# Cross-attention block on eight cores: third range turned earlier, a three-pass output projection, and shifted rows and low parts

## The chip, the cores and the metric

The kernel runs on the 8 cores of one Trainium2 chip, one launch, the same program on each core with 4 of the 32 batch entries. The time is the device time of the slowest core in microseconds. A profile is taken of one execution, on the slowest of its cores.

## What is computed

Two layers, all in float32, for x of 32 x 56 x 256 and a context of 32 x 1500 x 128. Shortened:

```python
# layer 0: gated cross-attention over all 1500 keys, no mask
mem = ctx @ W_mem.T
p = softmax(x @ mem.T / 16)
c = p @ mem
gate = sigmoid(concat(x, c) @ W_gate.T + b_gate)
x = rmsnorm(x + gate * c) * norm_w
# layer 1: 16 heads of 64, masked, then a feed-forward layer
q = layernorm(x, ln_q) @ Wq * 64**-0.5
k, v = split(ctx @ Wkv)
o = softmax(where(mask, q @ k.T, finfo.min)) @ v
x = x + tanh(attn_gate) * (o @ Wo)
x = x + tanh(ff_gate) * (gelu(layernorm(x, ln_ff) @ W1) @ W2)
```

The mask is true only for some of the last 375 keys of an entry, so the second attention falls on those alone as long as each entry has one; the kernel tests that at run time and takes the usual path (`fast`) or a general one.

## The kernel before

A core holds 4 batch entries (`NB`), as two halves (`HALVES`) of `J` = 2 entries. One entry has 56 rows, padded to 64, so that a half fills 128 partitions. Each engine has its own instruction list, written out by hand; semaphores order them, and each engine takes its list strictly in order. SyncE's queue issues nearly all loads in one order, at the start.

**Prologue, layer 0.** TensorE warms up with matmuls on a constant tile (`warm_up`, `WARM`; `keep_busy` does the same in holes). The context of half 0 arrives in three ranges of 500 keys per entry, keys on partitions, and TensorE turns it (`turn(c)`, line 920) into banks 3 and 4; VectorE and ScalarE copy the two entries out (`turned_in`). `gate_weights` (line 909) folds the memory projection into the gate's weights, when `gate_w` has arrived. `scores0` (line 935) makes the scores of a range, each range has its own maximum (line 621) and exponent (line 392), `probs0_T` (line 945) turns the probabilities, and `contexts0` (line 967) makes contexts of each range, which VectorE merges. `gate_rows` (line 978) and `gate_bias` (line 984) add x's part and the bias to the gate's sum; `projections0` (lines 995, 996) ends it. VectorE's `fuse` follows, then the norm: `moments`, `stats` on GpSimd, `hat` on VectorE, `rows1` (two transposes, line 1000), the scale and shift of the two turned tiles (`rows_in`, VectorE the first, line 705, ScalarE the second, line 427), `queries1` (line 1013) and `absorb` (line 1026), which multiplies each head's queries with its key weights. The results are split into a rounded high part (`queries_hi`, ScalarE, line 447) and a low part (`queries_lo`, VectorE, line 717), and the semaphore `v_q` counts the low parts: four for each half.

**Loop, layer 1.** 28 tiles of 128 query rows, 7 for each entry; tiles 0 to 13 are half 0, from 14 on half 1. In loop step n TensorE makes `score_tile(n + 4)` (three rounded matmuls, high x high, high x low, low x high, lines 1040 to 1042), then `probs_T(n + 1)` (three transposes, line 1051), then, at the end of a group of 2 or 3 tiles, `attend` (lines 1064 to 1066), then what is listed for that step. ScalarE: `probs_hi(n)` (line 459), listed work, `exp_tile(n + 3)` (line 452), outputs of a group (line 464). VectorE: reciprocal and normalise of tile n + 2 (lines 731, 736), `probs_lo(n)` (line 742), listed work, `masked(n + 4)` (line 725). A score needs the masking two tiles ahead, and

```python
pe.wait_ge(v_q, 4 * h + (2 if k < 3 else 4))
if n >= 2:
    pe.wait_ge(v_s, n - 1)
```

The rest of half 1's layer 0 and its first norm are listed at steps -3 to 12 of this loop, and half 0's value products (`values`, line 1080), output projection (`attention_out`, line 1088, plain float32), second layernorm and first hidden group at steps 15 to 26. GpSimd makes the low parts of keys and values (lines 295, 301), the mask's bias and the norms' roots.

**Tail (`last_stage`).** Half 1's projection, half 0's and half 1's hidden layer (`hidden`, line 1104) and output (`feed_forward_out`, line 1112), the second layernorm of half 1 (`rows2`), `results` on VectorE, and the stores.

Of the kernel before, what the change touches and what calls it, by code (L numbers as in the profile page):

```python
# [17 lines left out]
def xattn_kernel(nc, xt_wmem, gate_w, gate_rows_in, gate_bias_in, rows, ctxt_in, ctx_in, mask, mask_last, wq_in_d, wkt_in_d, wv_in_d, wo_in_d, w1_in_d,  # L18
# [30 lines left out]
    WARM = 8  # L49
# [4 lines left out]
    with ExitStack() as stack:  # L54
# [8 lines left out]
        def sem(name):  # L63
# [29 lines left out]

        ctx = sb("ctx", [128, HALVES, 3, J, 4, E])
# [29 lines left out]
        q_lo = sb("q_lo", [128, NB, NQ], f32r)  # L124
        vT = sb("vT", [128, HALVES, HP, J, SP])
# [6 lines left out]
        ones = sb("ones", [1, 128])  # L132
        warm = yd[:, 0, 0:128]
# [29 lines left out]
        PARTB = (3, 4, 6)  # L163
        SB, TBANK, OB = (0, 1), 2, 5
        QB = ((1, 2), (7, 6))
# [3 lines left out]
        W1B, YB = ((6, 7), (4, 5)), (6, 0)  # L169
# [5 lines left out]
        ctx_arrived = [[sem(f"ctx_arrived{h}{c}") for c in range(3)] for h in range(HALVES)]  # L175
        bias_in, pe_cT, v_cT, a_cTj = [sem(n) for n in ("bias_in", "pe_cT", "v_cT", "a_cTj")]
        a_w3, v_ws, v_wr, v_part = [sem(n) for n in ("a_w3", "v_ws", "v_wr", "v_part")]
# [13 lines left out]
            sem(n) for n in ("v_t1", "v_fused", "v_g", "a_ssq", "v_bns", "v_bn")]  # L191
        p_w, p_r2, p_rstd, v_hat, v_x1 = [sem(n) for n in ("p_w", "p_r2", "p_rstd", "v_hat", "v_x1")]
# [30 lines left out]
        def turned(c, j):  # L223
            return ps[:, 3 + j, 0:BANK0]
# [12 lines left out]
        def _(sp):  # L237
# [11 lines left out]
            load_ctx(0, 0)  # L249
# [29 lines left out]
        def _(pool):  # L279
# [24 lines left out]
            def stats(h):  # L304
# [5 lines left out]
                pool.wait_ge(p_w, 4 * h + 1)  # L310
                pool.wait_ge(v_bn, h + 1)
                g.tensor_tensor(u, w, mv[:, h, 1:2], ALU.add).then_inc(p_w, 1)
                pool.wait_ge(p_w, 4 * h + 2)
                g.tensor_tensor(r2, u, neg_half[:, :], ALU.pow).then_inc(p_r2, 1)
                g.tensor_scalar(v, ssq[:, h:h + 1], 1.0 / D, EPS0, ALU.mult, ALU.add).then_inc(p_w, 2)
                pool.wait_ge(p_w, 4 * h + 4)
                g.tensor_tensor(rstd, v, neg_half[:, :], ALU.pow).then_inc(p_rstd, 1)

            def stats2(h):
                u, r3 = [small[:, h, k:k + 1] for k in (5, 6)]  # L320
                pool.wait_ge(v_bn2, h + 1)
                g.tensor_scalar(u, mv[:, HALVES + h, 1:2], EPS1, None, ALU.add).then_inc(p_step, 1)  # L322
                pool.wait_ge(p_step, 2 + h)
                g.tensor_tensor(r3, u, neg_half[:, :], ALU.pow).then_inc(p_r3, 1)
# [23 lines left out]

            context_lo(0)
# [20 lines left out]
        def _(act):  # L370
# [44 lines left out]
            def gate(h):  # L415
                act.wait_ge(pe_z, h + 1)
                nc.scalar.activation(ya[:, h, :], ps[:, 7, 0:D], ACT.Tanh, scale=0.5).then_inc(a_t, 1)
# [12 lines left out]
            def rows_in(h):  # L430
                act.wait_ge(pe_hatT, h + 1)
# [35 lines left out]
            def values_in(h, k):  # L467
# [3 lines left out]
                    vT[:, h, 4 * k:4 * k + 4, :, 0:S],  # L471
                    ps[:, VB[h][k], 0:4 * T].rearrange("p (k j s) -> p k j s", k=4, j=J), ACT.Copy).then_inc(a_v, 1)

            def rows2_in(h):
                act.wait_ge(pe_hatT2, h + 1)
# [4 lines left out]
            def hidden_in(h):  # L480
                for k in range(2):
                    act.wait_ge(pe_h, 2 * h + k + 1)
                    nc.scalar.activation(
# [18 lines left out]
            def fast():  # L502

                for n in range(1 - LEAD, TILES):
# [6 lines left out]
                    elif n == 3:  # L512
                        squares(1)
                        rows_in(1)
# [5 lines left out]
                    elif n == 12:  # L520
                        queries_hi(1, 1)
                    elif n == 18:
                        values_in(0, 0)
                        values_in(0, 1)
                    elif n == 25:
                        rows2_in(0)
# [4 lines left out]
                values_in(1, 0)  # L531
                outputs_in(len(GROUPS) - 1)

            def general_path():
# [8 lines left out]
                values_in(0, 0)  # L543
                values_in(0, 1)
                rows2_in(0)
                general_attention(1)
                values_in(1, 0)

            def last_stage():
                values_in(1, 1)  # L550
                hidden_in(0)
                rows2_in(1)
                hidden_in(1)
# [3 lines left out]
            nc.scalar.activation(first_exp[:, :], ones[:, 0:1], ACT.Exp)  # L557
            act.wait_ge(v_flag, 1)
# [3 lines left out]
            turned_in(1)  # L562
            probs0_in(0, 0)
            turned_in(2)
# [19 lines left out]
            with act.If(general == 0):  # L584
                fast()
                last_stage()
            with act.Else():
                general_path()
                last_stage()

        @block.vector
        def _(dve):
# [71 lines left out]
            def contexts0_in(h):  # L664
                dve.wait_ge(v_rs0, h + 1)
                dve.wait_ge(pe_c0, 4)
                v.tensor_scalar(c0[:, h, :], ps[:, 6, 0:E], rsum0[:, h:h + 1], None, ALU.mult).then_inc(v_c0, 1)

            def contexts0_T_in(h):
                dve.wait_ge(pe_c0T, h + 1)  # L670
                v.tensor_copy(c0T[:, h, :], ps[:, 6, 0:128]).then_inc(v_c0T, 1)

            def fuse(h):
# [3 lines left out]
                v.scalar_tensor_tensor(out=ya[:, h, :], in0=ya[:, h, :], scalar=1.0, in1=ps[:, 6, 0:D],  # L677
# [8 lines left out]
            def moments(src, h, layer, mid, done):  # L686
# [3 lines left out]
                v.bn_aggr(mv[:, k, :], bst[:, k, :]).then_inc(done, 1)  # L690

# [16 lines left out]
            def rows_in(h):  # L708
                dve.wait_ge(pe_hatT, h + 1)
# [4 lines left out]
            def queries_lo(h, k):  # L714
                for r in range(2):
# [28 lines left out]

            def residual(h):
# [14 lines left out]
            def rows2_in(h):  # L760
                dve.wait_ge(pe_hatT2, h + 1)
# [28 lines left out]
            def fast():  # L790
                for n in range(-LEAD, TILES):
# [11 lines left out]
                    elif n == 3:  # L803
                        hat(1)
                        rms(1)
# [11 lines left out]
                    if n + LEAD < TILES:  # L817
                        masked(n + LEAD)

# [15 lines left out]
            def last_stage():  # L835
                residual(1)
                hat2(1)
                results(0)
# [491 lines left out]
```

## Time and profile before

| | |
|---|---|
| time, median of 3 runs | 121.87 us (121.76 to 122.12) |
| the profiled execution, its own time | 121.73 us |
| its span, slowest core (7) | 119.9 us |
| spans of the 8 cores | 118.2 to 119.9 us |
| granted TensorE clock, all cores | 1.0 |
| busy, TensorE / VectorE / ScalarE / GpSimd | 111.6 / 71.0 / 60.9 / 19.6 us |
| HBM read | 11.57 MB |

The span runs from the first to the last instruction of one core; the time of an execution has 1.8 us more. A matmul's end is modelled, so busy times of neighbours overlap; the distance from one start to the next is the better measure of what one costs. A float32 matmul is stored as two records; a transpose or a rounded (float32r) matmul as one. "Idle before" in brackets names what released an engine.

### The profile page before, as it was taken

To read this page: it belongs to the slowest core of one execution; us is meant where nothing else is said; L and a number is where in the kernel's file an instruction comes from. 1 tells how busy PE (TensorE), PEld (TensorE's weight loads), DVE (VectorE), ACT (ScalarE), POOL (GpSimd) and SP (SyncE) were. 2 spreads that over 40 slices of the span, in tenths; PEclk is the share of its full clock that TensorE was granted. 3 is DMA by queue.
4 is the path that set the end of the run, shared out by engine and by line. 5 is a ranking of instruction groups with operands and counts; after the bars stand their busy time and mean duration, and the time that the engine had idled before them with its cause. 6 is when DMAs were issued, how large, how long until landed. Compare 5 with 4: busy or idle time off the path is not lost.

```text
span 119.9 us, 2322 instructions; the slowest of 8 cores (118.2 to 119.9 us)
## 1 busy us (share of the span) xinstructions
PE 111.6 (93%) x832; PEld 95.7 (80%) x832; DVE 71.0 (59%) x212; ACT 60.9 (51%) x153; POOL 19.6 (16%) x31
## 2 busy tenths in 40 slices
PE   6989799999999999799998999999999999997990
PEld 6854558448997778699988989999998897986980
DVE  0525367458087899987689899957869510033001
ACT  4001785124962956096696877669386521901210
POOL 3000052349970420500000000000002000020000
DMA  3799999999895000000460000000000000001001
GB/s 125 183 282 297 335 299 342 336 246 268 288 307 213 5 0 0 0 5 0 107 243 5 0 0 3 0 5 0 0 0 0 0 5 0 0 0 47 11 8 46
DMA packets 3346, 12.03 MB, mean 100 GB/s; under 512 B 381, under 2 KB 770, under 8 KB 2946
## 3 DMA queue, kind: packets, MB, share of 16 engines
q1 hardware_dynamic: 3320, 11.83, 32.0%
q8 instruction: 8, 0.13, 0.5%
q14 instruction: 8, 0.07, 0.2%
q10 hardware_dynamic: 10, 0.00, 0.0%
HBM read 11.57 MB, written 0.26 MB: 99 GB/s over the span
## 4 chain that ended last, share of the span: by engine, by line
PE 61%; DVE 19%; DMA 6%; issue 6%; ACT 3%; SPq 1%; POOL 1%; DVEq 1%; ACTq 0%; POOLq 0%
PE ps L1104 6%; PE ps L1013 6%; DMA pack<-in_gate_w 6%; PE ps L1112 6%; PE ps L1051 5%; PE ps L1088 4%; PE ps L1040 4%; PE ps L1064 3%; DVE ctxT L725 3%; PE ps L1080 3%; PE ps L1066 3%; PE ps L1065 3%; DVE q_lo L717 3%; PE ps L967 2%; PE ps L1042 2%
## 5 line engine op out<-in xcount | busy, mean ns | idle before, releaser
L452 ACT ACTIVATE ctxT<-ctxT,cmin 128x375 f32<-128x375 f32 x28 | 17.0, 607 | 5.2 <-DVE cmin L725 4.8
L742 DVE TENSOR_TENSOR pT_lo<-ps,pT_hi 125x384 fp32r<-125x384 f32 x28 | 15.5, 552 | 4.8 <-ACT pT_hi L459 4.6
L725 DVE CUSTOM_DVE_ANT_0 ctxT<-ps,mbias 128x375 f32<-128x375 f32 x28 | 15.1, 541 | 2.0 <-PE ps L1042 1.2
L459 ACT ACTIVATE pT_hi<-ps 125x384 fp32r<-125x384 f32 x28 | 13.6, 485 | 3.0 <-PE ps L1051 3.0
L1051 PE MATMUL ps<-ident,ctxT 128*125 128x128 f32 x84 | 13.8, 274 | 0.1
L1051 PEld LDWEIGHTS ps<-ident,ctxT 128*125 128x125 f32 x84 | 12.7, 186 | 0.8 <-DVE ctxT L736 0.7
L736 DVE TENSOR_SCALAR ctxT<-ctxT,rsum 128x375 f32<-128x375 f32 x28 | 12.6, 450 | 1.0
L1040 PE MATMUL ps<-cT_hi,q_hi 128*128 128x376 f32 x28 | 11.5, 412 | 0.8 <-DVE cmin L725 0.7
L1064 PE MATMUL ps<-pT_hi,cn_hi 125*128 125x256 f32 (+1 forms) x36 | 11.8, 328 | 0.0
L1065 PE MATMUL ps<-pT_lo,cn_hi 125*128 125x256 f32 (+1 forms) x36 | 10.8, 300 | 0.0
L1066 PE MATMUL ps<-pT_hi,cn_lo 125*128 125x256 f32 (+1 forms) x36 | 10.8, 300 | 0.0
L322 POOL TENSOR_SCALAR small<-mv 128x1 f32<-128x1 f32 x2 | 0.5, 228 | 55.4 <-DVE mv L690 55.4
L1042 PE MATMUL ps<-cT_hi,q_lo 128*128 128x376 f32 x28 | 9.3, 334 | 0.0
L1041 PE MATMUL ps<-cT_lo,q_hi 128*128 128x376 f32 x28 | 9.3, 333 | 0.0
L464 ACT ACTIVATE oT<-ps 128x256 f32<-128x256 f32 (+1 forms) x12 | 5.0, 419 | 8.3 <-PE ps L1066 8.2
L1104 PE MATMUL ps<-ffT,w_shared 128*128 128x112 f32 x64 | 7.8, 277 | 0.7 <-DVE ffT L705 0.7
L1104 PEld LDWEIGHTS ps<-ffT,w_shared 128*128 128x128 f32 x64 | 7.4, 192 | 1.1 <-issue 0.9
L1013 PE MATMUL ps<-lnT,w_shared 128*128 128x112 f32 x64 | 7.7, 276 | 0.2 <-ACT lnT L427 0.2
L1013 PEld LDWEIGHTS ps<-lnT,w_shared 128*128 128x128 f32 x64 | 7.4, 192 | 0.3 <-issue 0.3
L1088 PE MATMUL ps<-wo,vT 128*128 128x256 f32 x32 | 7.6, 380 | 0.0
L1112 PE MATMUL ps<-ctxT,vT 128*128 128x256 f32 x32 | 7.2, 380 | 0.0
L1064 PEld LDWEIGHTS ps<-pT_hi,cn_hi 125*128 125x128 f32 x36 | 6.8, 188 | 0.3 <-issue 0.2
(121 smaller groups left out, 207.8 us busy)
## 6 DMA issues: line engine op xcount, KB each, us to landing
ctx<-in_ctx SPq DMA_DIRECT2D x6, 512.0 KB, 14.4
ctxT<-in_ctxt SPq DMA_DIRECT2D x3, 500.0 KB, 12.9
w_shared<-in_wq SPq DMA_DIRECT2D x2, 512.0 KB, 15.1
wo<-in_wo SPq DMA_DIRECT2D x1, 1024.0 KB, 21.0
ctxT<-in_w SPq DMA_DIRECT2D x1, 1024.0 KB, 7.3
w_shared<-in_w SPq DMA_DIRECT2D x1, 1024.0 KB, 5.8
wkT<-in_wkt SPq DMA_DIRECT2D x1, 512.0 KB, 16.1
wv<-in_wv SPq DMA_DIRECT2D x1, 512.0 KB, 19.7
```

The source lines that it names most:

```text
L452: nc.scalar.activation(v, v, ACT.Exp, bias=cmin[:, n:n + 1], scale=-1.0, accum_out=sums[:, n:n + 1]).then_inc(a_exp, 1)
L459: nc.scalar.activation(pT_hi[0:KP, u % 2, :, cols], transposed(n), ACT.Copy).then_inc(a_pT, 1)
L725: v.tensor_tensor_reduce(out=sc[:, n % RING, :], in0=ps[:, SB[n % 2], ODD:ODD + CH], in1=mbias[:, b, :], scale=-1.0, scalar=-NEG, op0=ALU. ...
L742: v.tensor_tensor(pT_lo[0:KP, u % 2, :, cols], transposed(n), pT_hi[0:KP, u % 2, :, cols].bitcast(fp32), ALU.subtract).then_inc(v_pT, 1)
L1013: ins = mm(ps[:, QB[h][k], i * T:(i + 1) * T], wq[:, k, t, i * 128:(i + 1) * 128], lnT[:, t, :], start=(t == 0), stop=(t == DT - 1))
L1040: mm(bank, q_hi[:, b, cols], cT_hi[:, b, :], start=True, stop=False)
L1051: ins = tr(ps[0:KP, TBANK + n % TB, t * 128:(t + 1) * 128], sc[:, n % RING, t * KP:(t + 1) * KP], ident[:, :])
L1064: mm(ps[:, OB, 0:w], cn_hi[0:KP, b, t, :], hi, start=(t == 0), stop=False)
L1065: mm(ps[:, OB, 0:w], cn_hi[0:KP, b, t, :], lo, start=False, stop=False)
L1066: ins = mm(ps[:, OB, 0:w], cn_lo[0:KP, b, t, :], hi, start=False, stop=(t == KT - 1))
L1104: ins = mm(ps[:, W1B[h][k], i * T:(i + 1) * T], w1[:, t, f * 128:(f + 1) * 128], ffT[:, t, :], start=(t == 0), stop=(t == DT - 1))
L1112: ins = mm(ps[:, YB[h], 0:D], h1T[:, h, f].rearrange("p j s -> p (j s)"), w2[:, f, :], start=(f == 0), stop=(f == FT - 1))
```

## The change

- **Third range.** `turn(2)` writes banks 5 and 6 in place of 3 and 4 and stands right behind `turn(1)`; ScalarE copies it out ahead of `probs0_in(0, 0)`. The first gate row of half 0 moves ahead of `contexts0(0, 1)`. The load of range 0 is cut in two, one for each entry. `WARM` goes from 8 to 9.
- **Bias.** The gate's bias is split into a rounded and a low part (ScalarE, GpSimd) and added by two rounded matmuls.
- **Gate rows of half 1.** They and the bias move from loop step 1 to the prologue, around `rows1(0)`, in place of five `keep_busy` matmuls of which one is left; bank assignments of half 1 (`GATEB`, `CTXB`, `MEMB`, `QB`) change with it.
- **Norm details.** The sums that feed the reciprocal roots are made on VectorE, in `moments`; the two transposes of `rows_T` are told one by one, so that VectorE's scale and shift starts after the first, and the first matmul of `queries1` and `hidden` waits for VectorE's tile only.
- **Rows shifted.** `rows1(1)` from step 3 to 4, both groups of `queries1(1)` one step later, `contexts0_T(1)` ahead of the transposes of step 1; VectorE's `rows_in(1)` and `rms(1)` at step 4.
- **Low parts shifted.** `queries_lo(1, 0)` was both rows at step 8 ahead of `masked(12)`; now one row behind `masked(12)`, the other behind `masked(13)`.
- **Three-pass projection.** `attention_out_split` uses rounded and low parts of the values and of `wo`: three rounded matmuls in place of one float32 matmul. ScalarE rounds `wo` at steps 6, 10, 14 and 16, GpSimd subtracts, VectorE makes the values' low parts.
- **Tail.** One of four tiles of `hidden(0, 1)` stands ahead of half 1's projection; `rows2(1)` stands ahead of the last of the 8 output matmuls of half 0, and VectorE's `rows2_in(1)` ahead of `results(0)`.

```diff
             load(mrow[:, :], mask, mrow_in)
-            load_ctx(0, 0)
+            for j in range(J):
+                load(ctx[:, 0, 0, j].rearrange("p t e -> p (t e)"), ctx_in[0, 0, :, j * 4 * E:(j + 1) * 4 * E],
+                     first_ctx[j])
...
# GpSimd
+            def out_weights_lo(k):
+
+                cut = slice(2 * k, 2 * k + 2)
+                pool.wait_ge(a_wo, k + 1)
+                g.tensor_tensor(wo_lo[:, cut, :], wo[:, cut, :], wo_hi[:, cut, :].bitcast(fp32),
+                                ALU.subtract).then_inc(p_wo, 1)
...
                 stats(1)
+                pool.wait_ge(pe_c0, 4)
+                g.memset(vT_hi[:, :, :, :, S:SP].bitcast(fp32), 0.0)
+                g.memset(vT_lo[:, :, :, :, S:SP].bitcast(fp32), 0.0).then_inc(p_pad_lo, 1)
+                for k in range(4):
+                    out_weights_lo(k)
+                hidden_pad(0)
                 stats2(0)
+                hidden_pad(1)
                 stats2(1)
...
# ScalarE, step n of the loop
+                    elif n in (6, 10, 14, 16):
+                        out_weights_hi((6, 10, 14, 16).index(n))
...
# VectorE
                 v.bn_aggr(mv[:, k, :], bst[:, k, :]).then_inc(done, 1)
+                dve.wait_ge(done, h + 1)
+                if layer:
+                    v.tensor_scalar(small[:, h, 5:6], mv[:, k, 1:2], EPS1, None, ALU.add).then_inc(v_u2, 1)
+                else:
+                    dve.wait_ge(p_w, h + 1)
+                    v.tensor_tensor(small[:, h, 1:2], small[:, h, 0:1], mv[:, k, 1:2], ALU.add).then_inc(v_u, 1)
...
                     elif n == 3:
                         hat(1)
+                    elif n == 4:
+                        rows_in(1)
                         rms(1)
-                        rows_in(1)
-                    elif n == 8:
-                        queries_lo(1, 0)
                     elif n == 12:
                         queries_lo(1, 1)
+                    elif n == 18:
+                        values_lo(0, 0)
+                    elif n == 19:
+                        values_lo(0, 1)
...
                     if n + LEAD < TILES:
                         masked(n + LEAD)
+                    if n in (8, 9):
+                        queries_lo(1, 0, (n - 8,))
+                values_lo(1, 0)
+                values_lo(1, 1)
...
                 residual(1)
                 hat2(1)
+                rows2_in(1)
                 results(0)
-                rows2_in(1)
...
# TensorE
+            def attention_out_split(h, k):
+
+                pe.wait_ge(p_wo, 4)
+                pe.wait_ge(v_v, 2 * h + (2 if h == 0 else k + 1))
+                for j in range(4 * k, 4 * k + 4):
+                    hi, lo = [x[:, h, j].rearrange("p j s -> p (j s)") for x in (vT_hi, vT_lo)]
+                    mm(ps[:, ATTB[h], 0:D], hi, wo_hi[:, j, :], start=(j == 0), stop=False)
+                    mm(ps[:, ATTB[h], 0:D], hi, wo_lo[:, j, :], start=False, stop=False)
+                    ins = mm(ps[:, ATTB[h], 0:D], lo, wo_hi[:, j, :], start=False, stop=(j == HP - 1))
...
-                attention_out(1, 0)
+                hidden(0, 1, (0,))
+                project(1, 0)
                 values(1, 1)
-                hidden(0, 1)
-                attention_out(1, 1)
-                feed_forward_out(0, 0)
-                feed_forward_out(0, 1)
+                hidden(0, 1, (1, 2, 3))
+                project(1, 1)
+                feed_forward_out(0, (0, 1, 2, 3))
+                feed_forward_out(0, (4, 5, 6))
                 rows2(1)
+                feed_forward_out(0, (7,))
...
             scores0(0, (0,))
             turn(1)
+            turn(2)
             probs0_T(0, (0,))
-            turn(2)
             scores0(0, (1, 2))
             contexts0(0, 0)
             probs0_T(0, (1, 2))
+            gate_rows(0, (0,))
             contexts0(0, 1)
             contexts0(0, 2)
-            gate_rows(0, (0,))
...
             scores0(1)
-            keep_busy(2, 3)
+            gate_rows(1, (0,))
+            gate_bias(1)
             rows1(0)
-            keep_busy(2, 2)
+            gate_rows(1, (1,))
+            keep_busy(2, 1)
```

## Rows read from the trace of the kernel before

**Rows 1.** The page's part 1: busy time, share, instructions.

```profile
PE 111.6 (93%) x832; PEld 95.7 (80%) x832; DVE 71.0 (59%) x212; ACT 60.9 (51%) x153; POOL 19.6 (16%) x31
```

**Rows 2.** Timeline of SyncE's queue, ranges 1 and 2; the third range's load, us to landing.

```profile
2.48 0.90 SPq L239 DMA_DIRECT2D ctx<-in_ctx  x2
...
ctx<-in_ctx SPq DMA_DIRECT2D x1, 512.0 KB, 9.2
```

**Rows 3.** Timeline, 9 to 19 us: start, us, what, idle before and its releaser.

```profile
9.35 0.73 PEld L909 LDWEIGHTS ps<-pack 128*128 128x128 f32 x4 [0.36 <-DMA pack<-in_gate_w]
...
13.15 0.67 PE L945 MATMUL ps<-ident,p 128*125 128x128 f32 x4 [0.67 <-ACT p L392]
...
14.61 1.90 PE L935 MATMUL ps<-ctxT,q0T 128*64 128x500 f32 x8
...
18.05 0.69 DVE L632 COPY p0T<-ps 125x512 f32<-125x512 f32 x1 [0.63 <-PE ps L945]
...
18.80 1.97 PE L967 MATMUL ps<-ctx,p0T 125*64 125x128 f32 x32
```

**Rows 4.** Timeline, first layernorm of half 0.

```profile
25.43 0.19 POOL L312 TENSOR_TENSOR small<-small,mv 128x1 f32<-128x1 f32 x1 [0.47 <-DVE mv L690]
...
27.89 3.80 PE L1013 MATMUL ps<-lnT,w_shared 128*128 128x112 f32 x32 [0.18 <-ACT lnT L427]
```

**Rows 5.** Timeline, loop steps 2 to 7.

```profile
48.50 0.55 DVE L725 CUSTOM_DVE_ANT_0 ctxT<-ps,mbias 128x375 f32<-128x375 f32 x1
...
50.42 0.44 PE L1000 MATMUL ps<-ident,ya 128*128 128x128 f32 x2 [0.78 <-DVE ya L695]
...
59.90 1.15 PE L1026 MATMUL ps<-qT,wkT 64*128 64x112 f32 x16
```

**Rows 6.** Timeline, scores 12 and 14, VectorE's steps 8 and 9.

```profile
60.97 0.44 PE L1040 MATMUL ps<-cT_hi,q_hi 128*128 128x376 f32 x1
...
63.42 0.41 PE L1040 MATMUL ps<-cT_hi,q_hi 128*128 128x376 f32 x1 [0.50 <-DVE cmin L725]
...
61.65 1.16 DVE L717 TENSOR_TENSOR q_lo<-ps,q_hi 128x448 fp32r<-128x448 f32 x2 [0.23 <-ACT q_hi L447]
62.72 0.54 DVE L725 CUSTOM_DVE_ANT_0 ctxT<-ps,mbias 128x375 f32<-128x375 f32 x1
...
64.18 0.54 DVE L725 CUSTOM_DVE_ANT_0 ctxT<-ps,mbias 128x375 f32<-128x375 f32 x1
```

**Rows 7.** Timeline, two rounded 256-wide matmuls; chain, one float32 projection call.

```profile
54.43 0.28 PE L1066 MATMUL ps<-pT_hi,cn_lo 125*128 125x256 f32 x1
54.55 0.28 PE L1064 MATMUL ps<-pT_hi,cn_hi 125*128 125x256 f32 x1
...
83.28 1.73 PE ps L1088 x8
```

**Rows 8.** Timeline, GpSimd's low part, VectorE's normalise; its line's ns, min/median/max.

```profile
40.66 1.94 POOL L301 TENSOR_TENSOR cn_lo<-ctx,cn_hi 125x768 fp32r<-125x768 f32 x1 [5.26 <-ACT cn_hi L383]
...
41.46 1.34 DVE L736 TENSOR_SCALAR ctxT<-ctxT,rsum 128x375 f32<-128x375 f32 x1
...
L736 DVE TENSOR_SCALAR ctxT<-ctxT,rsum x28: 414/417/1343, 39.5 to 92.8; 128x375 f32<-128x375 f32 x28
```

**Rows 9.** Timeline, second layernorm of half 0.

```profile
87.02 0.39 ACT L464 ACTIVATE oT<-ps 128x256 f32<-128x256 f32 x1 [1.76 <-PE ps L1066]
...
92.77 0.44 PE L1000 MATMUL ps<-ident,ya 128*128 128x128 f32 x2 [0.19 <-DVE ya L757]
```

**Rows 10.** Timeline, tail.

```profile
105.36 3.62 PE L1112 MATMUL ps<-ctxT,vT 128*128 128x256 f32 x16
108.82 0.38 PE L1000 MATMUL ps<-ident,ya 128*128 128x128 f32 x2
...
109.24 0.44 ACT L427 ACTIVATE ffT<-ps,pack 128x112 f32<-128x112 f32 x1 [4.54 <-PE ps L1000]
...
109.91 3.80 PE L1104 MATMUL ps<-ffT,w_shared 128*128 128x112 f32 x32 [0.71 <-DVE ffT L705]
```

More of the change, by code:

```diff
@@ L48, in xattn_kernel @@
     LEAD = 4
-    WARM = 8
+    WARM = 9
     TB = 3
@@ L91, in xattn_kernel @@
         wmz = sb("wmz", [128, 2, D])
+        halves_w = lent("halves_w", [128, 3 * HP * D], f32r)
+        wo_hi, wo_lo = [halves_w[:, k * HP * D:(k + 1) * HP * D].rearrange("p (j n) -> p j n", j=HP) for k in range(2)]
+        vT_lo = halves_w[:, 2 * HP * D:].rearrange("p (h k j s) -> p h k j s", h=HALVES, k=HP, j=J)
         ctx = sb("ctx", [128, HALVES, 3, J, 4, E])
@@ L712, in rows_in, with queries_lo @@
                 scale_shift(lnT, HATB[h], lnq_g, lnq_b).then_inc(v_lnT, 1)
-            def queries_lo(h, k):
-                for r in range(2):
+            def queries_lo(h, k, rows=(0, 1)):
+                for r in rows:
                     dve.wait_ge(a_q, 4 * h + 2 * k + r + 1)
@@ L954, in contexts0 @@
                     else:
-                        pe.wait_ge(v_p0T, 2 if c == 0 else 3)
-                    pe.wait_ge(v_t1, h)
+                        pe.wait_ge(v_p0T, 3)
                 else:
@@ L965, in contexts0 @@
                     for j in range(J):
-                        part = ps[SP * j:SP * j + SP, 6 if h else PARTB[c], 0:E]
+                        part = ps[SP * j:SP * j + SP, CTXB[1] if h else PARTB[c], 0:E]
                         ins = mm(part, p0T[0:KP, t * 128 + SP * j:t * 128 + SP * j + SP], keys_of(J * h + j, t),
@@ L975, in gate_rows, with gate_bias @@
                 if h:
-                    pe.wait_ge(v_q, 4)
+                    pe.wait_ge(v_t1, h)
                 for t in tiles:
-                    mm(ps[:, 7, 0:D], xT[:, t, h * 128:(h + 1) * 128], wgx[:, t, :], start=(h == 1 and t == 0),
+                    mm(ps[:, GATEB[h], 0:D], xT[:, t, h * 128:(h + 1) * 128], wgx[:, t, :], start=(h == 1 and t == 0),
                        stop=False)
-            def gate_bias():
-                pe.wait_ge(bias_in, 16)
-                pe.wait_ge(p_const, 2)
-                mm(ps[:, 7, 0:D], ones[0:1, :], bgate[0:1, :], start=True, stop=False)
+            def gate_bias(h):
+                pe.wait_ge(a_bhi, 1)
+                pe.wait_ge(p_blo, 1)
+                mm(ps[:, GATEB[h], 0:D], ones_r[0:1, :], bgate_hi[0:1, :], start=(h == 0), stop=False)
+                mm(ps[:, GATEB[h], 0:D], ones_r[0:1, :], bgate_lo[0:1, :], start=False, stop=False)
             def contexts0_T(h):
                 pe.wait_ge(v_c0, h + 1)
-                tr(ps[:, 6, 0:128], c0[:, h, :], ident[:, :]).then_inc(pe_c0T, 1)
-                if h:
-                    mm(ps[:, 7, 0:D], ones[0:1, :], bgate[0:1, :], start=False, stop=False)
+                tr(ps[:, CTXB[h], 0:128], c0[:, h, :], ident[:, :]).then_inc(pe_c0T, 1)
             def projections0(h):
@@ L994, in projections0, with rows_T @@
                 pe.wait_ge(v_wz, 2)
[L995 to L998 removed]
+                if h:
+                    pe.wait_ge(v_q, 4)
+                mm(ps[:, GATEB[h], 0:D], c0T[:, h, :], wmz[:, 0, :], start=False, stop=True).then_inc(pe_z, 1)
+                mm(ps[:, MEMB[h], 0:D], c0T[:, h, :], wmz[:, 1, :], start=True, stop=True).then_inc(pe_m, 1)
+            def rows_T(banks, h, told):
                 for t in range(DT):
[L1000 to L1001 removed]
+                    tr(ps[:, banks[t], 0:128], ya[:, h, t * 128:(t + 1) * 128], ident[:, :]).then_inc(told, 1)
             def rows1(h):
                 pe.wait_ge(v_hat, h + 1)
[L1005 removed]
+                rows_T(HATB[h], h, pe_hatT)
             def queries1(h, k):
```

169 lines of the change are left out of this document (100 added, 69 removed).

## The prediction

> **What bounds the kernel now.** I read the page's busy shares first: TensorE is busy 93% of the span, VectorE 59%, ScalarE 51% [rows 1]. An average like that says only which engine to follow, so I followed the chain that ended last in order of time, and then the timeline of each engine wherever the chain left TensorE. The chain has four kinds of stretch. Up to 28 us it alternates between TensorE and the evacuations of its banks, and TensorE waits often [rows 3]. From 42 to 51 us VectorE works back to back and TensorE waits for it [rows 5]. From 53 us TensorE issues without a gap, except at tile 14 [rows 6] and around the second layernorm of half 0 [rows 9]. The last 20 us are TensorE alone but for one hole of 0.7 us [rows 10]. So every edit is priced by the stretch in which it lies. The granted clock is 1.0 in all stretches. The profiled run took 121.73 us with a span of 119.9, so 1.83 us lie outside the span; the median of the runs is 121.87, that is 0.14 higher. The sum is made against 121.73.
>
> **1. Third range turned behind the second (prologue).** Today TensorE has nothing between the second range's transposes and the transposes of the first probabilities, which wait 0.67 us for ScalarE's exponent; only then comes turn(2), and the scores of ranges 1 and 2 start at 14.61 [rows 3]. Moved, turn(2) starts 0.9 us after turn(1) began, at 12.4, runs into the time of that wait, and the first transposes start at 13.3 instead of 13.15. Four of them take 0.45, so the scores start at 13.75: 0.85 earlier. VectorE's and ScalarE's copies of range 2 come 1.2 us earlier, so nothing new is waited for. What could be late is the load: its issue begins near 2.9 and it lands 9.2 later, at 12.1 [rows 2], 0.3 before it is wanted. The next link is the low wait at 18.80: contexts0(0, 1) waits for VectorE's copy of the transposed range 1, which starts at 18.05 and takes 0.69 [rows 3]. With everything 0.85 earlier that copy ends at 17.9; the first gate row, now put ahead of it, is a 256-wide float32 matmul, 0.43 us (8 records of the same width take 1.73, two records to a matmul [rows 7]), and ends at 18.16. So contexts start at 18.2 instead of 18.80: **-0.60**. The row was used before to fill VectorE's merge of the contexts; that hole stays open now, at no cost since the merge sets the time.
>
> The other edits ahead of 9.35 us: the first range comes as two loads, which puts one more issue of about 0.45 us ahead of the gate weights [rows 2]. TensorE starts the prologue's chain when those land, at 9.35 [rows 3]. I price this between 0 (the data queue has a backlog, since 512 KB issued at 2.9 need 9.2 us) and +0.45 (landing follows issue); I take +0.05, as the landing times are those of a full queue. One more warm-up matmul costs at most the 0.43 of a wide one, and the bias's rounding on ScalarE and GpSimd less than two short operations; all lie ahead of that landing, where TensorE waits anyway.
>
> **2. Norm details.** The variance sum moves from GpSimd (0.19 us and two handovers, [rows 4]) to VectorE, where a one-column operation follows in 0.19 without a handover; the reciprocal root then starts about 0.1 earlier. **-0.10** in the first layernorm. The gate rows and bias of half 1 replace warm-up matmuls there: 0.43 + 2 x 0.12 for the first group, 0.43 + 0.21 for the second, where 0.64 and 0.43 stood. The second group ends at about the moment at which lnT is ready, and the first query matmul no longer waits for ScalarE's half (which released it before [rows 4]). I take **-0.05** for all of it, bounds +0.1 and -0.2. Prologue in sum: -0.60 + 0.05 - 0.10 - 0.05 = -0.70.
>
> **3. Gate rows out of the loop, layernorm of half 1 one tile later.** Removed from tile 1: two gate rows and the bias, 3 x 0.43 = 1.29 us of TensorE. But the next projection waits for VectorE's copy of the context, and VectorE is back to back there; so this alone buys nothing. What buys is the order: rows1(1) stands at tile 4, behind score 8. Score 8 needs the masking that started at 48.50 and ends at 49.05; before, it stood behind rows1(1), which waited 0.78 us for the normalised rows and began at 50.42 [rows 5]. VectorE's added one-column operation delays masking and normalising by 0.2. So score 8 can start at 49.4 instead of 50.62 less the 0.2 of rows1(1): 1.02 earlier. Two waits come back. A score and its transposes take 0.85 (two of these, the 0.50 of wait and the 0.25 by which a modelled end runs on make the 2.45 between the scores of [rows 6]), so TensorE is at rows1(1) at 50.25, and the rows are ready at 50.42 + 0.2 and a handover: 0.4. Score 9 then needs masking 7, which follows the normalising and ends at 51.1, where TensorE is free at 50.9: 0.3. From there to absorb(1, 0), at 59.90 before [rows 5], the work is the same: -1.02 + 0.4 + 0.3, **-0.30**. (Bounds: 0, and -1.02, if no wait returns.)
>
> **4. Low parts of the queries of half 1 behind the masking.** This edit costs. Score 14 is the first of half 1 and needs v_q at 6, so both low parts of group 0. Today both are made in tile step 8, ahead of masking 12: they start at 61.65, masking 12 at 62.72, and score 14 starts at 63.42, 2.45 after score 12 [rows 6]. TensorE has only score 13 and two transposes to do meanwhile and waits 0.50. After the change the first low part follows masking 12 and the second follows masking 13. The chain from score 12 at 60.97: masking 12 at 61.67, first low part at 62.13, next step's reciprocal at 62.67 and 0.10 for its exponent, masking 13 another 0.99 on (from 63.19 to 64.18 in the rows), second low part 0.46 later at 64.2 and 0.62 long (a pair takes 1.16), 0.15 to TensorE: score 14 at 65.0, that is **+1.55**. Nothing is queued on TensorE that could fill it: transposes 11 and attention group 3 stand behind score 14. What VectorE gains by being a step ahead returns 0.1 us of waits: **-0.10**.
>
> **5. Three-pass projection.** A float32 256-wide matmul is 0.43 us; a rounded one starts every 0.12 [rows 7]. Four j: 12 x 0.12 = 1.42 against 1.73, so -0.31 in each of four calls. For half 0 the first -0.31 shifts the chain that starts at the output copy at 87.02 and ends in rows2(0) at 92.77, where TensorE waits for VectorE [rows 9]; the second is lost in that wait, and the variance operation adds 0.17: **-0.15**. For half 1 both count, on TensorE's own path: part of the tail below. What it needs: VectorE makes four low parts of 0.62 us (two in holes of the loop, two behind it), ScalarE four copies of 512 columns, each under twice the 0.39 of a 256-column one [rows 9], in its waits, GpSimd four subtractions (part 6). In the tail the low parts are covered by the first tile of hidden(0, 1), 0.46, and by the other three, 1.4, against 0.55 + 0.62 and handovers; if that cover is short it costs 0.1 to 0.2 us.
>
> **6. GpSimd's subtractions and the shared port.** One normalise took 1.34 us instead of 0.42, and it stands beside GpSimd's subtraction of 768 columns, 1.94 us, and ends 0.2 after it [rows 8]. Per column the four new ones of 512 take 1.29 each, at tiles 6 to 17 of the loop. I price them between 0 and 4 x 0.92 = 3.7 us, and take 0: at tiles 6 and 10 VectorE is ahead of TensorE, and at 14 and 16 ScalarE's rounding ends just as a normalise is under way. By that rule the trace agrees with [rows 8], and were each of the four to catch a normalise on TensorE's path the sum would be that of rival C.
>
> **7. Tail.** The two projection calls of half 1 give 2 x 0.31 = 0.62. rows2(1) now stands behind 7 of 8 output matmuls: 7 x 0.43 = 3.03 after their start at 105.36, where the normalised rows are just ready (they were 3.0 after it), and not 3.46 [rows 10]. Then from those transposes to the hidden matmuls: 0.42 to ScalarE's copy, 0.44 for it; the first matmul waits only for VectorE's half, which results(0) no longer precedes. The eighth matmul fills the wait. Hidden starts 3.9 after 105.36 instead of 4.55: -0.60 (bounds -0.3 and -0.7). Tail: **-1.2**.
>
> **Sum.** -0.70 - 0.30 + 1.55 - 0.10 - 0.15 - 1.2 = -0.90. From 121.73: 120.8 us, and 121.0 from the median. I say **120.8**.
>
> **Rivals.** A: the wait at tile 14 does not appear, because the second low part is done before TensorE gets there. For it: only one counter, v_q, decides. Against it: the row order above. It gives 120.8 - 1.55 = 119.3; chance 0.12. B: the prologue's cover fails: the third range or the gate weights land later (0.3 us of margin and up to 0.45 of issue), TensorE then sits in turn(2) with the probabilities ready behind it, and the -0.70 goes: 121.5; chance 0.18. C, slower: GpSimd's four subtractions stop VectorE. Place: tiles 6 to 17; price up to 3.7, half of it 1.85; it decides from 0.25 us per subtraction that reaches TensorE. It gives 120.8 + 1.85 = 122.6, up to 124.5. For it [rows 8]; against it VectorE's lead over TensorE; chance 0.12. D: the parts cancel, since each reordering only moves a wait, and nothing is left: 121.9; chance 0.06. My forecast: 0.52.
>
> **Numbers.** The forecast's own bounds are 120.2 to 121.5. To hold 8 in 10 the range takes B, part of A and D: 119.6 to 122.0. A measurement of this kernel can tell about 0.3%, 0.37 us. Faster: the forecast, A, and a third of B, 0.70; same: most of the rest of B, and D, 0.16; slower: C and little else, 0.14.
>
> **What would show it.** Turn(2) directly behind turn(1), contexts of ranges 1 and 2 starting about 0.6 earlier; a wait of about 2 us ahead of score 14, released by VectorE's second low part (L717's line); no wait ahead of rows1(1) over 0.5; projection calls of 1.4 us; the hole ahead of the last hidden matmuls gone. Wrong if: normalises beside GpSimd's new subtractions take over 1 us and TensorE waits behind them; the first projection or gate weights begin after 9.8; or values_lo holds the split projection at tile 20.

## The result, and the profile after

The changed kernel takes 122.64 us (median of 22 runs), the kernel before on the same chips 122.15 (22 runs). The ratio is 1.0065, interval 1.004 to 1.009: **slower by 0.65%, about 0.8 us**, where a gain of 0.9 us, to 120.8, was forecast. (Medians hold all runs, while ratios leave out those with one die over 1% behind the other or the whole over 1.5% above the fastest, so the two need not agree to the last digit.) The kernel before stood at 122.51 beside experiments 1 to 4 and at 122.98 beside 5 to 8.

The profiled execution took 124.2 us, the longest of the 22. Its cores do not agree, and the list of the cores is the first thing to read:

```profile
core 0: 121.1 us, clock 0.986
core 1: 120.9 us, clock 0.986
core 2: 120.0 us, clock 0.986
core 3: 121.7 us, clock 0.986
core 4: 122.4 us, clock 0.972
core 5: 118.3 us, clock 1.000
core 6: 121.2 us, clock 0.986
core 7: 118.4 us, clock 1.000
```

Before, all eight stood at 1.000 with spans of 118.2 to 119.9. Cores 5 and 7 keep the full clock and are faster than the median core before (119.5). The page's slices, made on core 4, show two dips of the granted clock:

```profile
PE 111.6 (91%) x842; PEld 96.5 (79%) x842; DVE 74.1 (61%) x220; ACT 63.0 (51%) x159; POOL 25.4 (21%) x36
...
PEclk9997699999999999999996799999999999999999
...
L1111 PE MATMUL ps<-cT_hi,q_hi 128*128 128x376 f32 x28 | 11.4, 406 | 2.3 <-DVE q_lo L768 2.1
...
L362 POOL TENSOR_TENSOR halves_w<-wo,halves_w 128x512 fp32r<-128x512 f32 x4 | 5.1, 1287 | 24.3 <-ACT halves_w L509 24.3
```

TensorE's busy time is that of [rows 1], VectorE has 3 us more, GpSimd 6 us more. The scores' line now has one wait of 2.1 us, released by VectorE's low part: it is the one announced for tile 14. The later of the two dips is the stretch behind that wait; the earlier one, in the prologue, comes up further down. What was not announced is how TensorE goes on behind it. The timeline of core 7 (start, us, what, idle before and releaser), where [rows 6] had score 14 at 63.42:

```profile
59.03 0.44 PE L1111 MATMUL ps<-cT_hi,q_hi 128*128 128x376 f32 x1
...
60.49 0.49 PE L1122 MATMUL ps<-ident,ctxT 128*125 128x128 f32 x3
63.09 0.44 PE L1111 MATMUL ps<-cT_hi,q_hi 128*128 128x376 f32 x1 [2.11 <-DVE q_lo L768]
63.36 0.33 PE L1112 MATMUL ps<-cT_lo,q_hi 128*128 128x376 f32 x1
63.53 0.34 PE L1113 MATMUL ps<-cT_hi,q_lo 128*128 128x376 f32 x1
63.70 0.49 PE L1122 MATMUL ps<-ident,ctxT 128*125 128x128 f32 x3
63.95 0.42 PE L1135 MATMUL ps<-pT_hi,cn_hi 125*128 125x384 f32 x1
```

And the same work on core 0:

```profile
59.94 0.44 PE L1111 MATMUL ps<-cT_hi,q_hi 128*128 128x376 f32 x1
...
61.39 0.49 PE L1122 MATMUL ps<-ident,ctxT 128*125 128x128 f32 x3
63.99 0.53 PE L1111 MATMUL ps<-cT_hi,q_hi 128*128 128x376 f32 x1 [2.11 <-DVE q_lo L768]
64.32 0.52 PE L1112 MATMUL ps<-cT_lo,q_hi 128*128 128x376 f32 x1
64.64 0.52 PE L1113 MATMUL ps<-cT_hi,q_lo 128*128 128x376 f32 x1
64.95 0.84 PE L1122 MATMUL ps<-ident,ctxT 128*125 128x128 f32 x3
65.44 0.67 PE L1135 MATMUL ps<-pT_hi,cn_hi 125*128 125x384 f32 x1
```

The wait is the same to the hundredth. Behind it core 7's third score matmul starts 0.17 after the one before it, core 0's 0.32. The windows of core 0 (us, busy time of each engine, PEclk, DMA) say why:

```profile
60.00:63.00 3.00, 1.88 (x14) 1.69 (x12) 2.49 (x8) 2.96 (x9) 0.00 (x0) 1.00 0.42 153
63.00:64.00 1.00, 0.01 (x1) 0.01 (x1) 1.00 (x4) 1.00 (x3) 0.45 (x1) 1.00 0.00 0
64.00:67.40 3.40, 3.40 (x12) 3.40 (x13) 2.42 (x7) 0.14 (x2) 0.82 (x1) 0.53 0.02 5
67.40:72.00 4.60, 4.60 (x41) 4.37 (x40) 2.72 (x8) 3.40 (x9) 0.00 (x0) 0.98 0.00 0
```

TensorE is fully busy from 64.0 to 67.4, at a granted clock of 0.53: but for the edges of the window that is the lower of its two levels, 1.2 of 2.4 GHz. The 12 matmuls from score 14 on take 3.52 us on core 0 (63.99 to 67.51) and the same 12 take 1.99 on core 7 (63.09 to 65.08). Directly ahead of the fall TensorE had waited for 2.11 us. The Trainium skill ("TensorE: Matmul & The Clock Gate", Part 1: The HAM clock gate) says that the clock is set by how busy TensorE has lately been, and that the lower level is that of an idle engine. The trace agrees on the six cores that fall here; two of the eight do not fall. Over the 22 runs, 84 core spans stand at a mean clock of 1.0 (median 118.9 us), 87 at 0.98 to 0.99 (median 120.4) and 5 lower; every run has 2 to 8 cores with a lowered clock, and in at least 20 of the 22 the slowest core is one of them. The kernel before is not free of such falls either: beside the experiments, 17 of its 224 core spans have a lowered mean clock.

**Stage by stage.** The distances between fixed instructions of TensorE repeat within 0.05 us from score 0 on, on every core that keeps its clock, so they are the means by which to find each term (us, from starts in the timelines):

```
                                 before       after        after     low parts back
                                 core 0       core 7       core 0    (first experiment) core 0
gate weights -> score 0          25.91        25.25        25.27     25.28
score 0 -> score 12              25.65        25.02        25.02     25.01
score 12 -> score 14              2.44         4.06         4.05      2.44
score 14 -> first projection     19.72        19.80        21.38     19.89
first projection -> rows2(0)      9.65         9.64         9.65      9.62
rows2(0) -> rows2(1)             16.06        15.05        15.06     15.06
rows2(1) -> last matmul's end     8.36         8.11         8.11      8.11
sum                             107.79       106.93       108.54    105.41
```

Core 7 gains 0.86 (0.88 against its own 107.81 before), close to the forecast. Core 0 loses another 1.58 in the stretch that starts with score 14, and nowhere else.

Ahead of score 0 the cores differ more than the table shows. From gate weights to score 0 all eight needed 25.90 to 26.18 before; after, five need 25.25 to 25.56, but core 6 needs 26.18, core 3 26.74 and core 4 26.87. On core 3, turn(2) waits for the load of the third range, which is issued at 3.43 and lands 10.0 us later, at 13.43 (the first line is of the view of DMA issues):

```profile
ctx<-in_ctx SPq DMA_DIRECT2D x1, 512.0 KB, 10.0
...
11.19 1.04 PE L991 MATMUL ps<-ident,ctx 125*128 125x125 f32 x8
13.49 1.04 PE L991 MATMUL ps<-ident,ctx 125*128 125x125 f32 x8 [1.26 <-issue]
```

Core 6 has the same (9.6 us to landing, a wait of 0.75). Core 4 waits 1.93 us for the second piece of range 0, and its clock stands at 0.51 from 10.8 to 14.2: that is the earlier dip. So the three slowest cores of this execution (4, 3 and 6) are those that have no gain in the prologue and fell at score 14 as well.

The tail on core 7, which answers to [rows 10]:

```profile
104.56 3.18 PE L1197 MATMUL ps<-ctxT,vT 128*128 128x256 f32 x14
107.58 0.38 PE L1071 MATMUL ps<-ident,ya 128*128 128x128 f32 x2
107.80 0.60 PE L1197 MATMUL ps<-ctxT,vT 128*128 128x256 f32 x2
108.43 3.80 PE L1188 MATMUL ps<-ffT,w_shared 128*128 128x112 f32 x32
112.06 3.63 PE L1197 MATMUL ps<-ctxT,vT 128*128 128x256 f32 x16
```

No hole is left: from the output matmuls to the hidden ones 3.87 us, where 4.55 stood.

### The profile page after: what moved, and what is told of

It is laid out like the page before. It is cut to its first block, busy times and chain, and to the rows that moved or that the text cites. A ratio compares the mean times of both kernels' runs of the same rounds, so it can differ in the third digit from the quotient of the medians.

```text
span 122.4 us, 2375 instructions; the slowest of 8 cores (118.3 to 122.4 us)
## 1 busy us (share of the span) xinstructions
PE 111.6 (91%) x842; PEld 96.5 (79%) x842; DVE 74.1 (61%) x220; ACT 63.0 (51%) x159; POOL 25.4 (21%) x36
## 4 chain that ended last, share of the span: by engine, by line
PE 70%; DVE 15%; DMA 6%; issue 4%; ACT 2%; SPq 1%; DVEq 0%; ACTq 0%
PE ps L1188 6%; PE ps L1084 6%; DMA ctx<-in_ctx 6%; PE ps L1197 6%; PE ps L1006 5%; PE ps L1111 5%; PE ps L1122 5%; PE ps L1037 4%; PE ps L1135 4%; DVE ctxT L776 3%; DVE pT_lo L793 3%; PE ps L1136 3%; PE ps L1137 3%; PE ps L1151 3%; PE ps L1113 3%
## 5 line engine op out<-in xcount | busy, mean ns | idle before, releaser
L1122 PE MATMUL ps<-ident,ctxT 128*125 128x128 f32 x84 | 14.2, 280 | 0.4 <-DVE ctxT L787 0.3
L787 DVE TENSOR_SCALAR ctxT<-ctxT,rsum 128x375 f32<-128x375 f32 x28 | 13.2, 472 | 1.0
L493 ACT ACTIVATE oT<-ps 128x256 f32<-128x256 f32 (+1 forms) x12 | 5.0, 415 | 10.3 <-PE ps L1137 10.2
L362 POOL TENSOR_TENSOR halves_w<-wo,halves_w 128x512 fp32r<-128x512 f32 x4 | 5.1, 1287 | 24.3 <-ACT halves_w L509 24.3
L1111 PEld LDWEIGHTS ps<-cT_hi,q_hi 128*128 128x128 f32 x28 | 5.4, 192 | 4.0 <-DVE q_lo L768 2.8
## 6 DMA issues: line engine op xcount, KB each, us to landing
w_shared<-in_wq SPq DMA_DIRECT2D x2, 512.0 KB, 14.4
```

Source lines behind the costliest of these rows:

```text
L1111: mm(bank, q_hi[:, b, cols], cT_hi[:, b, :], start=True, stop=False)
L1122: ins = tr(ps[0:KP, TBANK + n % TB, t * 128:(t + 1) * 128], sc[:, n % RING, t * KP:(t + 1) * KP], ident[:, :])
```

## The experiments

Theory: the shift of the low parts (part 4) alone makes the kernel slower, by the wait and by the clock that falls behind it. Rivals: the wait alone at a larger size, GpSimd's subtractions (rival C), or a load that comes late (rival B).

**1. Low parts back in step 8**, all else as changed.

```diff
+                    elif n == 8:
+                        queries_lo(1, 0)
                     elif n == 12:
...
-                    if n in (8, 9):
-                        queries_lo(1, 0, (n - 8,))
```

> The changed kernel with one edit undone: both low parts of the queries of group 0, half 1, again in VectorE's step 8, ahead of masking 12. Theory 1 (the wait ahead of score 14 costs twice: 1.55 us as a wait, and about 1.7 us more on the cores whose TensorE clock falls right behind it): the wait of 2.1 us shrinks to 0.5, no core falls below a clock of 1.0 at 60 to 70 us, and the time is about 2.3 us below the kernel before, 119.5 to 119.9, ratio 0.98. Theory 2 (the clock falls for some other reason, the four subtractions on GpSimd or the denser loop around them): the wait shrinks, 1.55 us are gained, but the clock still falls: ratio 0.993. Theory 3 (the loss against my sum lies in the prologue's loads): ratio 0.993 as well, with the loss visible before 30 us.

Measured: 120.06 us, ratio to the kernel before 0.982 (0.977 to 0.988), median core 117.4, and no core's mean clock below 0.996 in any of 6 runs (in the trace, what is missing from 1.0 falls behind the last matmul, where it costs nothing). The wait ahead of score 14 is the old one:

```profile
60.64 0.49 PE L1122 MATMUL ps<-ident,ctxT 128*125 128x128 f32 x3
61.63 0.41 PE L1111 MATMUL ps<-cT_hi,q_hi 128*128 128x376 f32 x1 [0.50 <-DVE cmin L776]
```

So one edit turns a gain of 1.8% into a loss of 0.65%. This is also the fastest version of the study.

**2. The wait kept, but filled** with 8 float32 matmuls on the constant tile. Nothing that they make is read.

```diff
+                if n == 14:
+                    pe.wait_ge(v_s, n - 1)
+                    for _ in range(FILLERS):
+                        mm(ps[:, SB[0], 0:128], warm[:, :], warm[:, :], start=True, stop=True)
                 pe.wait_ge(v_q, 4 * h + (2 if k < 3 else 4))
```

> The changed kernel, with 8 extra 128-wide float32 matmuls on the constant tile into the drained score bank, between the wait for masking and the wait for the low parts ahead of score 14. Nothing of the order changes: score 14 still starts 4.0 us after score 12. Theory 1: about 1.7 us of the 2.1 us of wait are now busy, the clock stays at 1.0 and the time is what I forecast for the change, 120.8 to 121.2, ratio 0.991. If the clock falls anyway (theories 2 and 3), ratio 1.0065 as for the changed kernel.

Measured: 121.92 us, ratio 0.9986 (0.994 to 1.003). Score 14 comes 4.05 us after score 12 as in the changed kernel, but the idle time is 0.32. Core 3:

```profile
61.25 1.95 PE L1109 MATMUL ps<-yd 128*128 128x128 f32 x16
63.52 0.44 PE L1116 MATMUL ps<-cT_hi,q_hi 128*128 128x376 f32 x1 [0.32 <-DVE q_lo L769]
```

In 12 runs of 8 cores six cores show a lowered clock (four of them in one run of 134.46 us), where 22 runs of the changed kernel show 92 (of 96 and of 176). This parts the two costs: the same lateness without the idleness leaves the clock up. The median core is at 118.9, that of the changed kernel's cores that kept their clock. The gain is smaller than the expected one (0.991), and the forecast's own 0.9 us would be 0.993, just outside the interval; so the fall of the clock is not all that was missed. The stages say where the rest is. From score 0 to the end the eight cores need 81.67 to 81.73, where 81.83 to 81.89 stood before: on cores that keep their clock the wait takes back nearly all that the other parts gain there, as forecast (-0.20). What should be left is the prologue's gain, and the eight cores need 25.28 to 26.81 there against 25.90 to 26.18 before: some cores have it, and some are later than before.

**3. The shift alone** in the kernel before.

> The kernel before with one edit alone: the two low parts behind masking 12 and masking 13. Theory 1: score 14 starts 4.0 us after score 12 instead of 2.45, TensorE waits about 2.1 us, the clock falls behind it on most cores; +1.5 us for the wait and up to +1.7 for the clock, ratio 1.02 to 1.026. Theories 2 and 3: +1.5 us only and no fall of the clock, ratio 1.012.

Measured: 126.53 us (124.37 to 138.69), ratio 1.020 (1.012 to 1.027; it rests on three of the seven runs). Cores that keep the clock have 120.8 (+1.5 against the 119.3 of the kernel before), those that fall 122.25 (+1.45 more). Windows of core 3:

```profile
62.00:66.70 4.70, 2.65 (x26) 2.35 (x24) 4.01 (x12) 3.98 (x11) 0.00 (x0) 1.00 0.23 96
66.80:70.20 3.40, 3.40 (x12) 3.40 (x13) 1.93 (x6) 0.11 (x2) 0.00 (x0) 0.50 0.02 5
70.20:76.00 5.80, 5.70 (x47) 5.26 (x46) 3.91 (x12) 4.27 (x12) 0.00 (x0) 1.00 0.00 0
```

The clock is exactly 0.50 here, GpSimd does nothing in these stretches, and the wait ahead is again 2.11. So neither GpSimd nor another edit is needed for it. (Core 3 also fell in the prologue, at about 8.8 us, behind a wait of 1.31 for a load; the other seven did not.)

**4. Experiment 1 with range 0 loaded whole again** (one load of 512 KB, one wait).

> As the run with the low parts back, and the load of range 0 of the context in one piece again. In the trace of the changed kernel one core (4) turned the first entry at 6.5 us, waited 1.9 us for the second piece, and its clock fell at 10.9 us for 3.4 us. Theory 3 (the split load costs): 0.3 to 0.8 us faster than the run with the split. Otherwise the two agree within 0.3 us.

Measured: 120.08 us, ratio 0.982 (0.976 to 0.988): the split load changes nothing that can be told. One core (2) has a fall of the clock in the prologue here too, from 11.0 to about 14.4, behind a wait of 2.95 for the load in one piece; so that of core 4 in the changed kernel is not owed to the split.

**5. Experiment 1 with the plain projection** (no rounded halves of `wo` and of the values, no subtractions).

> The changed kernel with the queries' low parts back in step 8, and in it the plain float32 projection again (no rounded halves of wo or vT, no subtractions on GpSimd, no low parts of the values on VectorE). Theory 1 (part 5 as priced, -0.77 in sum, nothing lost elsewhere): every core 0.75 longer than e1_low_back, ratio to the kernel before 0.989. Theory 2 (the half of the loop behind score 14, which in e1_low_back is 0.20 longer than before although nothing was added to TensorE there, pays for GpSimd's subtractions and VectorE's low parts): only 0.4 to 0.5 longer, ratio 0.986, and the stretch from score 14 to the first projection back at 19.69 us from 19.89.

Measured: 120.6 us, ratio 0.982 (0.976 to 0.989), median core 117.7 (117.4 in experiment 1). The ratios of experiments 1, 5 and 6 are equal to the third digit, with intervals of about 0.006 to either side, so terms of this size rest on the stages and not on the ratios. By stages on core 0: score 14 to first projection 19.70 (back from 19.89), first projection to rows2(0) 9.87 (from 9.62), rows2(0) to rows2(1) 15.52 (from 15.06). So the three-pass projection gives 0.25 in half 0 and 0.46 in half 1 and costs 0.19 in the loop: 0.52 in all. Theory 2 holds, and its 0.19 is all that rival C came to.

One core of this trace (3, the slowest, 123.3 us) shows that the fall of the clock needs no single stop of 2 us. It fell twice, at 13.5 us behind a wait of 1.75 for a load, and at 48.0 behind waits of 0.39, 0.40 and 0.99 between 44 and 48 us:

```profile
44.00:48.00 4.00, 2.22 (x13) 1.40 (x11) 3.93 (x14) 2.15 (x6) 0.31 (x1) 1.00 0.00 0
48.00:51.40 3.40, 3.40 (x11) 3.04 (x12) 2.59 (x9) 0.97 (x3) 0.00 (x0) 0.51 0.00 0
```

The changed kernel's core 7 has a wait of 0.99 at the same instruction and kept its clock.

**6. Experiment 1 with the third range turned back** behind the first probabilities.

```diff
             turn(1)
-            turn(2)
             probs0_T(0, (0,))
+            turn(2)
```

> The changed kernel with the queries' low parts back in step 8, and in it the third range's transposes and ScalarE's copy of them behind the first probabilities again. Theory 1 (part 1 holds): from gate weights to score 0 about 25.9 us again instead of 25.3, each core 0.6 longer than e1_low_back, ratio 0.987. Theory 2 (what shortened the prologue is the norm details and the gate rows, not the third range): 0.1 to 0.2 longer, ratio 0.983.

Measured: 120.32 us, ratio 0.982 (0.976 to 0.988), median core 118.0 (+0.6). From gate weights to contexts0(0, 1) all cores need 9.71 to 9.81, in experiment 1 five need 8.94 to 9.06 and the others 9.13, 9.26 and 10.04. The last, core 4, shows what it waits for:

```profile
11.19 1.07 PE L991 MATMUL ps<-ident,ctx 125*128 125x125 f32 x8
13.22 1.04 PE L991 MATMUL ps<-ident,ctx 125*128 125x125 f32 x8 [0.96 <-issue]
```

Turn(2) starts 0.96 late with its banks free. The profile names no releaser, but the times of the third range's load settle it: on this core it is issued at 3.42 and lands 9.7 later, at 13.12, and turn(2) starts at 13.22; on core 0 it is issued at 3.41 and lands 8.3 later, at 11.71, and turn(2) does not wait. So the edit is worth 0.86 on a core whose load is early, and the latest core is 0.23 later than with the old order (10.04 against 9.81). Of the 0.6 of the median core 0.26 is left in the kernel's time, which the scatter of 6 runs each (119.66 to 120.62 and 120.06 to 120.53) does not tell from nothing.

**7. Experiment 1 with the old order of the tail.**

```diff
-                hidden(0, 1, (0,))
                 project(1, 0)
                 values(1, 1)
-                hidden(0, 1, (1, 2, 3))
+                hidden(0, 1)
...
-                feed_forward_out(0, (4, 5, 6))
+                feed_forward_out(0, (4, 5, 6, 7))
                 rows2(1)
-                feed_forward_out(0, (7,))
```

(and `results(0)` ahead of `rows2_in(1)` on VectorE)

> The changed kernel with the queries' low parts back in step 8, and in it the old order of the tail: hidden(0, 1) whole behind the values, rows2(1) behind all eight output matmuls, results(0) ahead of rows2_in(1) on VectorE. Theory 1 (part 7 holds, -0.60): rows2(0) to TensorE's last matmul about 0.6 longer than in e1_low_back, ratio 0.987; and if the low part of the values is then uncovered, up to 0.5 more (TensorE waits for it ahead of the first split projection of half 1). Theory 2 (the hole was hidden by results and the last copy anyway): no longer, ratio 0.982.

Measured: 121.27 us, ratio 0.989 (0.982 to 0.997), median core 118.3 (+0.9). On core 0 rows2(0) to rows2(1) is 15.76 (+0.70) and rows2(1) to the end 8.39 (+0.28), with the hole back:

```profile
107.06 0.38 PE L1071 MATMUL ps<-ident,ya 128*128 128x128 f32 x2
108.19 3.79 PE L1188 MATMUL ps<-ffT,w_shared 128*128 128x112 f32 x32 [0.75 <-DVE ffT L756]
```

Theory 1 holds, with the uncovered low part (TensorE waits 0.20 for it, at 97.80): 0.98 in all.

**8. Both low parts behind masking 12**, in one step, in the changed kernel.

```diff
-                    if n in (8, 9):
-                        queries_lo(1, 0, (n - 8,))
+                    if n == 8:
+                        queries_lo(1, 0)
```

> The changed kernel with both low parts of group 0 of half 1 still behind the masking, but both in step 8 (behind masking 12) instead of one in step 8 and one in step 9. Theory 1 (the wait of 2.1 us comes from the second low part standing behind a whole VectorE step, and the clock falls because of that wait): the wait ahead of score 14 is 0.5 to 0.7 us, no core's granted clock falls behind it, ratio 0.981 to 0.984 as e1_low_back. Theory 2 (any low part behind the masking costs, since masking decides TensorE's order): a wait over 1 us stays and the ratio is 0.99 or more.

Measured: 120.21 us, ratio 0.983 (0.977 to 0.989), no core's mean clock below 0.998 in 6 runs. Core 0:

```profile
60.26 0.49 PE L1122 MATMUL ps<-ident,ctxT 128*125 128x128 f32 x3
61.41 0.44 PE L1111 MATMUL ps<-cT_hi,q_hi 128*128 128x376 f32 x1 [0.66 <-DVE q_lo L768]
```

Score 14 comes 2.60 after score 12 against 2.44. So it is not the order behind the masking that costs but the second low part's place in the next step: 0.16 against 1.62 and a fallen clock.

## Why the prediction was wrong

The step that failed is the pricing of part 4's wait, and with it the sentence that **the granted clock is 1.0 in all stretches**. That was read off the kernel before and carried over to the changed one, which has a 2-us stop of TensorE that the one before has nowhere in the loop. The wait itself was forecast at +1.55 and measured +1.62 (4.06 against 2.44), at the place and with the releaser named. (The prediction's own times, score 12 at 60.97 and score 14 at 65.0, give +1.58 over the 2.45; 1.55 is a slip.) Its second cost, +1.58 on core 0 and 1.45 to 1.5 in the medians, was priced at nothing. As it falls on about half of all core spans and at least two cores in each run, the slowest core nearly always pays it: -0.86 + 1.58 = +0.7 from the stages, +0.8 in the result. That the two agree so well is in part luck, since the slowest core often lacks the prologue's gain, which core 7 has. None of the rivals had the fall; C's time was nearly hit, by another mechanism.

A second step failed, for the slowest core alone: the cover of part 1, 0.3 us between the landing of the third range and its use, was read off one core. Experiment 2, in which the clock stays up, is at 0.9986 and not at the 0.993 of the forecast for this reason, as far as its stages show.

The other steps, by stages of cores that keep their clock:

- **Part 1, and 2 (-0.75 without the loads).** Measured -0.64 on core 0 and -0.73 on core 7, each against itself: right on a core whose load is early. Up to contexts0(0, 1), where part 1 ends, it is -0.41 and -0.53 of the -0.60. The late load was rival B's, at 0.18. In the changed kernel's profiled execution the third range lands at 11.5 to 13.4 on the eight cores, and turn(2) waits for it up to 1.26. Its issue starts at 3.42, where it started at 2.94 before, but the median of the eight landings is 11.9 in both executions, so no cost of the extra issue shows. Gate weights start at 8.5 to 9.7 after and at 7.7 to 9.4 before, but at 8.3 to 10.3 in experiment 3, which loads as before: this scatter can't be put down to the extra issue. Whether +0.05 was right stays open.
- **Part 3 and the returned waits (-0.30, -0.10).** Measured -0.61 to -0.63 from score 0 to score 12. The starts of the scores place it: 0.43 of it is there at score 6 (10.24 after score 0 on core 7, where 10.67 stood), ahead of the moved rows. So what was done around step 1, the gate rows and the bias taken out and `contexts0_T(1)` put ahead of the transposes, which the prediction put at nothing, brought the larger part; which of the two it was is not shown. The moved rows brought some 0.2, and the waits that I let come back ahead of rows1(1) and score 9 did not come.
- **Part 5, half 0 (-0.15).** Measured -0.01 from the first projection to rows2(0): 0.25 from the matmuls, less 0.22 which stands in experiment 5 against the kernel before (9.87 against 9.65) and which I put down to the variance operation. Ahead of the first projection it costs 0.17 to 0.19 in experiment 1, and 0.06 to 0.08 on the cores 5 and 7 of the changed kernel. One call takes 1.50 us (core 0, 85.37 to 86.87), where 1.42 was put.
- **Part 6 (0, up to 3.7).** No more than the 0.19 in which GpSimd's and VectorE's share were not parted. Zero was close. One normalise beside a subtraction took 0.99 instead of 0.42 (core 7, at 63.14), and TensorE does not wait behind it.
- **Part 7 (-1.2).** Measured -1.25: 0.46 by the projection (calls of 1.50) where 0.62 was said, 0.79 by the order where 0.60 was said. Right in sum, 0.2 off in both halves, so the sum is helped by luck. (7 x 0.43 is 3.01 and not 3.03, which changes nothing.)

From gate weights to the end the sum said -0.95, and the cores 5 and 7 with the full clock measured -0.78 and -0.88. The bookkeeping of waits was good in sum; it was for cores that never slow down and whose loads are early. Not settled: why two cores in the profiled execution go through the same 2.11-us wait and keep the clock, and why one core of experiment 5 loses it behind shorter ones.

## What to carry to other kernels

In this kernel a new stop of TensorE of some 2 us cost its length and then, on many of the cores, about 1.5 us more at half clock; price both, and remember that with eight cores the unluckiest sets the time. If such a wait can't be removed, fill it with matmuls that nobody reads: that kept the clock up here on nearly all cores, at no cost. An edit that asks for a load earlier needs its margin from the latest core, not from one: here the landing of one load spread over 1.9 us. When small operations are moved behind a step of a busy engine, look how many whole steps they move: one step further made score 14 ten times later (1.62 us) than the order within the step did (0.16).

## What the runs showed of the hardware

- TensorE's granted clock fell to 0.50 (1.2 GHz) behind an idle time of 2.11 us, stayed there for about 3.4 us though TensorE was busy all that time, and came back. Behind waits of 0.50 and 0.66 at the same place no trace shows a fall, and no core's mean clock is below 0.996 in 6 runs each.
- The fall is not certain: 92 of 176 core spans of the changed kernel have a lowered mean clock, 38 of 56 with the shift alone, 6 of 96 with the wait filled, 0 of 48 in experiment 1, and 17 of 224 in the kernel before. A mean clock does not say where a core fell.
- Nor is it bound to this wait. In the traces the other falls are in the prologue, behind waits of 1.31 to 2.95 us (experiments 3, 4 and 5 and core 4 of the changed kernel), and once at 48.0 us behind waits of 0.39, 0.40 and 0.99 (experiment 5).
- Identical stages of TensorE from score 0 on repeat within 0.05 us at full clock on the cores of one execution, while the third range's load lands 1.9 us apart (11.54 to 13.43) on the cores of one execution.
